# One stacked product for the LoRA term of the first feed-forward, by way of transfers over a scratch tensor

**Profile.** How to read it: one execution, slowest core, us unless ns; L and a number is a source line. 1 busy time by engine, 2 the same in 40 slices (tenths; PEclk the granted TensorE clock), 3 DMA queues, 4 the chain that set the end, 5 groups by cost and what they waited for, 6 DMA issues and landing times.

```text
span 246.0 us, 5050 instructions
## 1 busy us (share of the span) xinstructions
PE 230.1 (94%) x1708; PEld 169.1 (69%) x1708; DVE 184.8 (75%) x459; ACT 128.8 (52%) x281; POOL 134.7 (55%) x212
## 2 busy tenths in 40 slices
PE   4799979999999999999999999996898999999993
PEld 3696657867786677587676577655566576688781
DVE  6358987764999598598879299948999896566832
ACT  2667888646078634464522742355384648364330
POOL 5225998999997857129545138219352165066320
PEclk9999999999999999999999999999999999999998
DMA  7999994210000000000000000000001000011112
GB/s 197 390 421 361 287 400 182 55 41 34 3 0 4 0 3 0 4 0 1 3 0 3 1 0 3 0 3 1 0 3 43 4 22 23 0 51 37 44 50 78
DMA packets 6648, 16.93 MB, mean 69 GB/s; under 512 B 992, under 2 KB 992, under 8 KB 5856
## 3 DMA queue, kind: packets, MB, share of 16 engines
q1 hardware_dynamic: 6336, 16.60, 18.6%
q10 hardware_dynamic: 288, 0.01, 0.1%
HBM read 14.51 MB, written 2.10 MB: 68 GB/s over the span
## 4 chain that ended last, share of the span: by engine, by line
PE 83%; DVE 10%; issue 3%; DMA 2%; ACT 0%; SPq 0%; DVEq 0%
PE bank L1477 38%; PE bank L1468 9%; PE bank L1538 7%; PE bank L1617 6%; PE bank L1604 6%; PE bank L1587 5%; PE bank L1525 3%; PE bank L1531 3%; PE bank L1631 2%; DMA wkv<-in_wkv 2%; DVE NM L1107 2%; DVE ON L1146 2%; PE bank L1609 1%; PE bank L1493 1%; DVE gw L1164 1%
## 5 line engine op out<-in xcount | busy, mean ns | idle before, releaser
L673 ACT ACTIVATE PT<-bank 128x512 f32<-128x512 f32 x64 | 33.8, 604 | 33.4 <-PE bank L1609 33.4
L1107 DVE TENSOR_REDUCE NM<-bank 128x4 f32<-128x512 f32 x64 | 40.6, 680 | 4.4 <-PE bank L1587 4.4
L605 ACT ACTIVATE XN<-X,shift,rstd 128x512 f32<-128x512 f32 x32 | 25.8, 812 | 13.6 <-POOL shift L392 12.7
L390 POOL TENSOR_TENSOR ve<-mv,eps_t 128x1 f32<-128x1 f32 x32 | 6.7, 208 | 46.0 <-DVE mv L1042 45.9
L403 POOL TENSOR_TENSOR X<-X,gbias 128x512 f32<-128x512 f32 x16 | 21.1, 1319 | 12.9 <-ACT XN L605 12.8
L1061 DVE SCALAR_TENSOR_TENSOR X<-bank,small,X 128x512 f32<-128x512 f32 x24 | 17.8, 746 | 12.6 <-PE bank L1477 12.6
L1477 PE MATMUL bank<-wq_s,H 128*128 128x512 f32 x96 | 24.3, 402 | 0.6 <-issue 0.6
L1477 PE MATMUL bank<-wo_s,HC 128*128 128x512 f32 x96 | 24.4, 403 | 0.0
L1477 PE MATMUL bank<-w_s,H 128*128 128x512 f32 x96 | 24.2, 400 | 0.0
L1040 DVE BATCH_NORM_STATS2 stats<-X 128x6 f32<-128x512 f32 x32 | 22.0, 687 | 2.8 <-DMA X<-in_x 2.3
L1477 PEld LDWEIGHTS bank<-wo_s,HC 128*128 128x128 f32 x96 | 17.5, 189 | 5.1 <-issue 1.3
(11 more groups left out here) (143 smaller groups left out, 471.3 us busy)
## 6 DMA issues: line engine op xcount, KB each, us to landing
X<-in_x SPq DMA_DIRECT2D x8, 256.0 KB, 7.6
ct<-in_ctx_t SPq DMA_DIRECT2D x8, 256.0 KB, 5.8
C<-in_ctx SPq DMA_DIRECT2D x8, 256.0 KB, 5.2
out<-X SPq DMA_DIRECT2D x8, 256.0 KB, 2.0
PT<-in_lora_a SPq DMA_DIRECT2D x1, 1024.0 KB, 8.5
w_raw<-in_w SPq DMA_DIRECT2D x1, 1024.0 KB, 10.7
PT<-in_lora_b SPq DMA_DIRECT2D x1, 1024.0 KB, 12.7
wq_raw<-in_wq SPq DMA_DIRECT2D x1, 1024.0 KB, 14.7
```

The lines of the kernel that those rows point to most:

```text
L605: act.activation(XN[:, n % XNBUF], X[:, s], ACT.Identity, bias=shift[:, layer, s], scale=rstd[:, layer, s]).then_inc(xn_ready[layer], 1)
L673: act.activation(PT[:, 2 * (n % TILES) + n // TILES], bank_of(f"S2_{s}_{n}")[:], ACT.Exp).then_inc(on["exp1_done"], 1)
L1107: dve.tensor_reduce(NM[:, s % 2, gp, :, 2 * m:2 * m + 2].rearrange("p g r -> p r g"), bank_of(f"S1_{s}_{n}")[:].rearrange("p (r g t) -> p ...
```

**Old kernel.**

| | before |
|---|---|
| median of 3 runs | 248.18 us (246.6 to 248.49) |
| profiled execution, its own time | 247.84 us |
| its span | 246.0 us |
| PE busy (matmul) | 230.1 us (94%) |
| PEld busy (weight load) | 169.1 us (69%) |
| DVE busy | 184.8 us (75%) |
| ACT busy | 128.8 us (52%) |
| POOL busy | 134.7 us (55%) |
| chain that ended last, by engine | PE 83%; DVE 10%; issue 3%; DMA 2% |

**Computes.**

```python
x = x + jnp.tanh(g_xattn[0]) * _L0_xattn_ref(ctx_4096, ctx_4096, _layernorm(x, axis=-1))
x = x + jnp.tanh(g_ffn[0]) * _L0_ffn_ref(_layernorm(x, axis=-1), ...)      # below
x = x + jnp.tanh(g_xattn[1]) * _L1_xattn_ref(_layernorm(x, axis=-1), ctx_4096, ctx_4096, ...)
x = x + jnp.tanh(g_ffn[1]) * _L1_ffn_ref(_layernorm(x, axis=-1), ...)

# _L0_ffn_ref
base_out = jnp.matmul(x, kernel) + bias
A_eff = jnp.einsum('bn,nri->bri', gate, lora_A)
B_eff = jnp.einsum('bn,nor->bor', gate, lora_B)
Ax = jnp.einsum('bri,bti->btr', A_eff, x_flat)
delta_flat = jnp.einsum('bor,btr->bto', B_eff, Ax)
Ax_s = jnp.einsum('ri,bti->btr', lora_A_shared, x_flat)
delta_flat = delta_flat + jnp.einsum('or,btr->bto', lora_B_shared, Ax_s)
```

**Modification.** The B rows of the four elements of a half (`b_g`) are written to a scratch tensor in DRAM. For each element they are read back as 96 rows: high, low, high. The rows of A·x, no longer masked, stand in `AXS`; for each element three transfers bring its 32 rows into `AXT` as 96 rows: high, high, low. One product of 96 rows then stands for three of 128. The columns of `a_g` are laid out by element to that end. The lead-in has 30 transposes instead of 12. The first two `ct` loads come ahead of the first `C` load, and the orders of all engines, of the banks and of the normalized tiles are new.

```diff
+PARTS = ((0, 0), (0, 1), (1, 0))
+BSBUF = 4
-        mask_b = sb("mask_b", [HALF])
-        b_g = sb("b_g", [2, 2, D], F32R)
+        b_st = sb("b_st", [BSBUF, D], F32R)
+        b_g = sb("b_g", [2, 2, D], F32R, at=where["HC"])
-        AXT = sb("AXT", [2, 2, P], F32R)
+        AXS = sb("AXS", [2, 2 * P], F32R)
+        AXT = sb("AXT", [2, P], F32R)
+        b_flat = nc.dram_tensor("b_flat", (2, 2, P, D), F32, kind="Internal").ap()
...
+            def load_lora_b(s):
+                sp.wait_ge(on[f"b_saved{s // HALF}"], 16)
+                if s >= BSBUF:
+                    sp.wait_ge(*filled_at(f"FFN0_{s - BSBUF}"))
+                for n, (_, j) in enumerate(PARTS):
+                    sp.dma_start(b_st[R0 * n:R0 * (n + 1), s % BSBUF].bitcast(F32),
+                                 b_flat[s // HALF, j].rearrange("(k b r) d -> b k r d", k=SUB, b=HALF)[s % HALF]).then_inc(
+                                     b_st_in[s % BSBUF], 16)
+            def stack_lora_rows(p):
+                sp.wait_ge(on["axt_hi"], p + 1)
+                sp.wait_ge(on["axt_lo"], p + 1)
+                for s in (2 * p, 2 * p + 1):
+                    if s >= 2:
+                        sp.wait_ge(*filled_at(f"FFN0_{s - 2}"))
+                    rows = slice(R0 * (s % HALF), R0 * (s % HALF + 1))
+                    for n, (i, _) in enumerate(PARTS):
+                        sp.dma_start(AXT[R0 * n:R0 * (n + 1), s % 2].bitcast(F32),
+                                     AXS[rows, i, s % 2 * P:(s % 2 + 1) * P].bitcast(F32)).then_inc(axt_in[s % 2], 16)
...
+            load_context_turned(1)
             load_context(0)
             load_x(1)
-            load_context_turned(1)
...
+            load_lora_b(0)
+            load_lora_b(1)
             load_context_turned(5)
             load_context(5)
+            stack_lora_rows(0)
             load_x(6)
             load_x(7)
+            load_lora_b(2)
+            load_lora_b(3)
             load_context_turned(6)
             load_context(6)
+            stack_lora_rows(1)
             load_context_turned(7)
             load_context(7)
+            load_lora_b(4)
+            load_lora_b(5)
+            load_lora_b(6)
+            load_lora_b(7)
+            stack_lora_rows(2)
+            stack_lora_rows(3)
...
+            def save_lora_b(h):
+                act.wait_ge(on["beff_lo"], h + 1)
+                act.dma_start(b_flat[h].rearrange("i p d -> p i d"), b_g[:, h].bitcast(F32)).then_inc(on[f"b_saved{h}"], 16)
...
-            def axt_high(s):
-                act.wait_ge(*filled_at(f"AX_{s // 2}"))
-                act.wait_ge(on["mask_made"], 6)
-                if s >= 2:
-                    act.wait_ge(*filled_at(f"FFN0_{s - 2}"))
-                act.activation(AXT[:, s % 2, 0], bank_of(f"AX_{s // 2}")[:, (s % 2) * P:(s % 2 + 1) * P], ACT.Copy,
-                               scale=mask_b[:, s % HALF:s % HALF + 1]).then_inc(on["axt_hi"], 1)
+            def axt_high(p):
+                act.wait_ge(*filled_at(f"AX_{p}"))
+                if p:
+                    act.wait_ge(axt_in[0], 16 * len(PARTS) * p)
+                    act.wait_ge(axt_in[1], 16 * len(PARTS) * p)
+                copy(AXS[:, 0], bank_of(f"AX_{p}")[:, 0:2 * P]).then_inc(on["axt_hi"], 1)
...
-            def axt_low(s):
-                dve.wait_ge(on["axt_hi"], s // 2 * 2 + 2)
-                dve.scalar_tensor_tensor(out=AXT[:, s % 2, 1], in0=bank_of(f"AX_{s // 2}")[:, (s % 2) * P:(s % 2 + 1) * P],
-                                         scalar=mask_b[:, s % HALF:s % HALF + 1], in1=AXT[:, s % 2, 0].bitcast(F32),
-                                         op0=ALU.mult, op1=ALU.subtract).then_inc(on["axt_lo"], 1)
+            def axt_low(p):
+                dve.wait_ge(on["axt_hi"], p + 1)
+                minus_hi(AXS[:, 1], bank_of(f"AX_{p}")[:, 0:2 * P], AXS[:, 0]).then_inc(on["axt_lo"], 1)
...
             def ffn0_lora(s):
-                h = s // HALF
-                pe.wait_ge(on["beff_lo"], h + 1)
-                pe.wait_ge(on["axt_lo"], s + 1)
-                filled_by(split_products(bank_of(f"FFN0_{s}")[:], lambda i, c: AXT[:, s % 2, i], lambda j, c: b_g[:, h, j], 1,
-                                         first=False), f"FFN0_{s}")
+                pe.wait_ge(b_st_in[s % BSBUF], 16 * len(PARTS) * (s // BSBUF + 1))
+                pe.wait_ge(axt_in[s % 2], 16 * len(PARTS) * (s // 2 + 1))
+                rows = slice(0, R0 * len(PARTS))
+                filled_by(pe.matmul(bank_of(f"FFN0_{s}")[:], AXT[rows, s % 2], b_st[rows, s % BSBUF], start=False, stop=True),
+                          f"FFN0_{s}")
...
-            warm_up(12)
+            warm_up(30)
             keys_values(0)
...
+            lora_down(0)
             scores0(3)
-            lora_down(0)
+            normalized(0, 4)
             ffn0(0)
+            context0(3)
+            scores0(4)
+            normalized(0, 5)
             ffn0_lora(0)
-            context0(3)
             normalized(1, 2)
-            normalized(0, 4)
             ffn0(1)
             ffn0_lora(1)
...
```

More of the change, by code:

```diff
@@ L204, in build @@
         ctx_t_in = [stack.enter_context(nc.semaphore(f"ctx_t_in{s}")) for s in range(TBUF)]
+        b_st_in = [stack.enter_context(nc.semaphore(f"b_st_in{s}")) for s in range(BSBUF)]
+        axt_in = [stack.enter_context(nc.semaphore(f"axt_in{s}")) for s in range(2)]
+        b_flat = nc.dram_tensor("b_flat", (2, 2, P, D), F32, kind="Internal").ap()
         ln_var, ln_shift, xn_ready, resid_done = (
@@ L441, in _ @@
             k_add(2)
+            ln_scale(1, 0)
             w0_low(0)
             w0_low(1)
+            ln_scale(1, 1)
+            wq_low(0)
+            ln_scale(0, 3)
             w0_low(2)
-            wq_low(0)
-            ln_scale(1, 0)
+            ln_scale(0, 4)
+            wq_low(1)
             w0_low(3)
-            ln_scale(1, 1)
+            ln_scale(1, 2)
+            ln_scale(0, 5)
             k_add(3)
-            ln_scale(0, 3)
-            bias_by_gate(0)
-            wq_low(1)
@@ L453, in _ @@
             wq_low(2)
             wq_low(3)
+            bias_by_gate(0)
             add_bias(1, 0)
[L456 to L460, removed]
+            ln_scale(1, 3)
+            bias_by_gate(1)
             ln_scale(2, 0)
             add_bias(1, 1)
-            ln_scale(1, 3)
+            ln_scale(0, 6)
             add_bias(1, 2)
+            ln_scale(2, 1)
+            add_bias(1, 3)
             wo_low(0)
+            ln_scale(0, 7)
@@ L466, in _ @@
+            rotate_queries(0)
+            ln_scale(1, 4)
+            ln_scale(1, 5)
+            add_bias(1, 4)
+            ln_scale(2, 2)
+            rotate_queries(1)
             wo_low(1)
             wo_low(2)
-            wo_low(3)
[L469 to L478, removed]
@@ L479, in _ @@
-            ln_scale(2, 2)
-            w_base_low(3)
-            add_bias(1, 5)
[L482 to L487, removed]
+            w_base_low(0)
+            w_base_low(1)
+            ln_scale(2, 3)
+            w_base_low(2)
+            w_base_low(3)
+            rotate_queries(2)
+            wo_low(3)
+            add_bias(1, 5)
+            outputs_lo(0)
@@ L488, in _ @@
             k_add(4)
-            outputs_lo(0)
-            rotate_queries(3)
             ln_scale(2, 4)
             ln_scale(2, 5)
+            ln_scale(1, 6)
+            rotate_queries(3)
+            add_bias(1, 6)
+            ln_scale(1, 7)
+            add_bias(1, 7)
             rotate_queries(4)
+            k_add(5)
             outputs_lo(1)
-            add_bias(1, 7)
-            k_add(5)
             ln_scale(3, 0)
             add_bias(3, 0)
-            ln_scale(3, 1)
+            k_add(6)
@@ L503, in _ @@
             ln_scale(2, 7)
-            k_add(6)
             outputs_lo(3)
             rotate_queries(6)
+            ln_scale(3, 1)
+            ln_scale(3, 2)
             k_add(7)
-            ln_scale(3, 2)
+            expert_operand_lo(0)
+            outputs_lo(4)
+            add_bias(3, 1)
             ln_scale(3, 3)
             rotate_queries(7)
-            outputs_lo(4)
-            expert_operand_lo(0)
-            add_bias(3, 1)
             ln_scale(3, 4)
+            expert_operand_lo(1)
             add_bias(3, 2)
-            expert_operand_lo(1)
             outputs_lo(5)
+            expert_operand_lo(2)
+            add_bias(3, 3)
             ln_scale(3, 5)
-            add_bias(3, 3)
-            expert_operand_lo(2)
+            expert_operand_lo(3)
+            add_bias(3, 4)
             outputs_lo(6)
-            add_bias(3, 4)
-            expert_operand_lo(3)
+            expert_operand_lo(4)
+            add_bias(3, 5)
             ln_scale(3, 6)
-            add_bias(3, 5)
-            expert_operand_lo(4)
+            expert_operand_lo(5)
+            add_bias(3, 6)
             outputs_lo(7)
-            add_bias(3, 6)
-            expert_operand_lo(5)
             expert_operand_lo(6)
```

(295 more changed lines are left out.)

327 lines of the change are left out of this document (140 added, 187 removed).

**Outcome.** Slower: a run takes 1.2% more time than it did.

The changed kernel takes 250.28 us (median of 11 runs, 248.87 to 252.63); the kernel before, beside it, takes 247.66 us. The ratio is 1.012, with a 95% interval of 1.0088 to 1.0152: slower by 1.2%.

The account below looks back on a forecast made before the run. TensorE was taken to bound the kernel around the change. 248.2 - 3.7 (products) - 1.3 (lead-in) + 0.7 (waits) = 243.9; the forecast was 243.7 us, range 239.8 to 248.6.

Parts of the forecast that it names:

- most of that hides: Before the first LoRA product: about 6 us of other TensorE work hides most of the added transfers, leaving 0.7 us of waits.
- strongest way to the other side: Row transfers land late, TensorE stands about 2 us per pair, SyncE loads slip: 8 us back, near 251 us; slower over 1%: 0.14.
- The sixteen products, 3.7 us: LoRA term: one of three products per element stays; sixteen products of 0.23 us go, taking 3.7 us off.
- TensorE is busy for 47.8 of 50 us: Between 25 and 75 us TensorE bounds the kernel, so work taken off moves everything behind forward, if no new wait replaces it.
- The lead-in, 1.3 us: Before the first projections: a longer lead-in fills TensorE's 3.15 us wait for wkv, avoiding the lower clock level; 1.3 us gained.
- The orders as neutral: The new orders throughout the kernel were taken to neither gain nor lose time.

**Why the prediction was wrong.**

The main cause of the slowdown: the first LoRA product of the changed kernel stands 7.28 us for transferred rows, whose transfers are held up on SyncE's queue behind its wait for the save of B, and the twelve products behind it run at the lower clock and cost 5.27 instead of 3.05 us. When the reads of B for the first two elements came from a scratch tensor written at the start, with the same sizes and at the same place in the queue, so that SyncE no longer stood for the save, the product waited 0.68 us and the kernel took 243.41 us; as it is, it takes 250.28. So this one wait, with what follows from it, costs 6.9 us, more than all the rest of the change brings (4.2 us).

- **The step that failed: "most of that hides", 0.7 us of waits.** The prediction set about 6 us of other TensorE work against one landing of 2 to 8 us. The work is there: the down product starts at 30.69 us and takes 1.70, and TensorE comes to the LoRA product at 38.7. What stands on the path is not one landing but a line on one in-order queue: the save of B lands 7.15 us after its issue (28.83 to 35.98 us), while 2.5 MB of weights and expert tables issued from 20.1 to 23.4 us still run (the save of the other half, as large but issued at 34.30 us, towards their end, takes 3.5 us); SyncE stands for it, then spends 4.06 us on issuing six reads of B, 0.9 us on two loads of the context, and reaches the rows, ready since 33.26 us, at 41.12; the product starts at 45.98. That is 17 us from the save to the product. The prediction did have this line as its strongest way to the other side, with 251 us, close to what came; but it put 2 us on each of four pairs, and the whole wait falls on the first.
- **The price of an issue was left out.** The landing times of the kernel before, from which the prediction counted, say how long transfers take to land, not what they cost the queue. In the trace after, six issues of 32-row transfers take 3.75 to 4.06 us of SyncE's time. With the rows put ahead of the reads of B the kernel took 249.36 us: in its profiled execution the product waited 4.8 us for B instead. The Trainium skill ("DMA: Bandwidth & Descriptors", Issuing engines are not separate DMA queues) calls the time to start a transfer "usually small relative to the DMA itself"; here one row transfer is 0.6 us to issue and 2.5 us to land, so smaller, but twelve in one line are 7.8 us of issue, and in this kernel that line is on the path. The same section of the Trainium skill states that transfers of all issuing engines run on the same 16 DMA engines. The save agrees, which ScalarE issued beside SyncE's loads: 7.15 us, and 9.2 us when it was issued 4.1 us earlier, further into the loads. With the save that much earlier the kernel took 247.88 us.
- **The sixteen products, 3.7 us: over-sized.** The distance of their starts (0.23 us each, in the prediction) is right as TensorE's own time, but with two of the three products left out of the kernel before, and nothing else changed, only 1.1 us came off (ratio 0.9956, 0.9928 to 0.9984). A part of the rest goes with a lower mean granted clock (0.990 against 0.996 over ten and nineteen executions); how the rest divides between this and other waits is not shown. That TensorE is busy for 47.8 of 50 us was not enough to price work taken off it by its own time.
- **The lead-in, 1.3 us: right in size, its mechanism shown in part.** Alone with the load order it gave about 1.0 us, and the first projections fell from 3.75 to 1.89 us. That they ran at the lower level was read from their pace, and it fell out as read. But the prediction put the level down to the gap of 3.15 us before them, and nothing shows that the gap brought it. The twelve transposes ahead of the gap already ran at that pace: 2.82 us, over 0.2 us each, where four later ones of the same size take 0.11 us each (7.95 to 8.39 us in the trace after). And in the run with one product instead of three, which opens as the kernel before does, the gap was 1.62 us and the first projections took 3.75 us all the same. What the longer lead-in brings is that TensorE has reached its higher level when the projections begin.
- **The orders as neutral: too low.** With the new orders, the lead-in and the load order, and the old three products, the kernel took 244.82 us; the lead-in alone 246.57. About 1.8 us are the orders' own, by the medians of two runs.

Summed by medians: 247.7 before, 246.6 with the lead-in, 244.8 with the orders, 243.4 with the stacked product and its transfers without the wait for the save, 250.3 with it. The stages come from separate runs, and the 243.4 has the widest interval (0.9774 to 0.9961 of before). Not shown is how the 6.9 us split between the landing of the save and the issues behind it: the run without that wait also had the reads of B issued early, at 24.92 us, and in 2.76 us instead of 4.06. Nor is 6.9 the sum of the wait and the slower products, 7.3 and 2.2 us. In the profiled execution without the wait for the save TensorE came to the product 3.0 us later than in that of the changed kernel (41.7 against 38.7 us): its first projections began 1.1 us later (7.32 against 6.22), and from about 27 to 31 us it ran at the lower level. The changed kernel, on its side, ran at the lower level once more, behind its wait at 77 us, and the run without the wait for the save did not.

**What to carry to other kernels.**

When a product's operands come to depend on transfers, add up the whole line from the producer to the product: landing of each store that is read back, and every issue that stands ahead on the same in-order queue, at the price that the trace shows for an issue of that shape. A wait in an in-order queue holds everything behind it, ready or not: here rows that were ready at 33.26 us were issued at 41.12. A stall of TensorE also costs what its clock loses behind it, here 2.2 us on top of 7.3.

**What the runs showed of the hardware that was not expected.**

- The six reads of B (32 rows of 2 KB each) cost SyncE about 0.65 us each to issue and the row transfers about 0.6 us, against 0.33 to 0.58 us for a 256 KB load over 128 rows: fewer bytes, and no cheaper issue. The number of rows does not make it: six reads of the same 32 rows of 2 KB from one unbroken piece of a scratch tensor took 0.42 us each. The reads of B gather four blocks of eight rows; that this makes the difference fits, but was not tested alone.
- In the kernel before, the first projections ran at half their later pace (3.75 us against 1.97), and so did the twelve transposes ahead of them, while the granted clock of the stretch reads 1.00. The pace showed what the clock's row did not. With thirty transposes the projections took 1.89 us. How many of the thirty are slow differs: they took 4.87 us in the profiled execution of the changed kernel and 6.38 us in that with the new orders and the old LoRA term.
- After a wait of only 2.0 us for a bank, the granted clock of the next stretch was 0.84 (26 to 37 us) in four of the five profiled executions with the new orders; in that of the changed kernel itself the same wait was followed by full pace (1.00 from 26 to 33 us). In these four the first projections also began 1.0 to 1.5 us later than in the changed kernel's; whether that has to do with it was not tested. The late start and the lower clock together brought TensorE to the LoRA product at 41.4 to 41.7 us instead of 38.7, in the three of the four that have the transfers. So a wait of one profiled execution is compared with that of another only together with the time at which TensorE came to it.
